# A Flamingo layer pair on one core: new structures for both attentions, the experts and the opening, all at once

### What does this kernel compute?

```python
def attention0(q_in, ctx, group_prob, mask):
    q, k, v = heads(q_in @ wq + bq), heads(ctx @ wk + bk), heads(ctx @ wv + bv)
    logits = einsum('bhqd,bhkd->bhqk', q, k) / sqrt(8) + (1 - mask)[:, None] * -1e9
    attn = softmax(logits) * group_prob[:, None]
    return merge(einsum('bhqk,bhkd->bhqd', attn, v)) @ wo + bo

def experts0(x):
    scores, idx = top_k(x @ Wg + bg, 2)
    comb = (one_hot(idx, 8) * softmax(scores)[..., None]).sum(axis=1)
    h = einsum('td,edf->etf', tokens, W1) + b1[:, None]
    y = einsum('etf,efd->etd', where(even, gelu(h), silu(h)), W2) + b2[:, None]
    return einsum('te,etd->td', comb, y)

def attention1(q_in, ctx, mask):        # mask is (1, 1, 256, 1601)
    scores = where(mask == 0, -1e9, einsum(q, k) / sqrt(8))
    return merge(einsum(softmax(scores), v)) @ wo.T + bo

def experts1(x):
    logits = (x @ w_red) @ normalised(wg).T
    idx, score = argmax(softmax(logits)), max(softmax(logits))
    return (gelu(x @ w1[idx] + b1[idx]) @ w2[idx] + b2[idx]) * score

x = x + tanh(g_xattn[0]) * attention0(layernorm(x), ctx, side, mask0)
x = x + tanh(g_ffn[0])   * experts0(layernorm(x))
x = x + tanh(g_xattn[1]) * attention1(layernorm(x), ctx, mask1)
x = x + tanh(g_ffn[1])   * experts1(layernorm(x))
```

### Which lines change?

Every phase is written anew; only the fallback for the second attention, for another mask, stays.

- Opening: constants and the queries of layer 0 move into the phase that makes keys and values; one chunk of 512 query rows is done with every second context batch.
- First attention (`weighed_attention`): no hardware loop; the keys of a head are split in two halves of 801 that lie in partitions 0 to 47 and 64 to 111, each multiplied by its own copy of the queries into its own PSUM banks; pieces are turned three at a time ahead of the multiplication with the values; GpSimd makes the mask term, and x and its row statistics stay in SBUF.
- Second attention (`late_attention`): scores are made twice. Once as before, only for the minimum of a row, and once with keys as rows and queries as columns, with the minimum put in as three more rows of the contraction and the mask added by a matmul with the identity. The exponential of these is multiplied with the values as it is, and the row sum comes from a column of ones in the values; nothing of 128x128 is turned but the result.
- Experts: lists of the tokens in each slot are made by matmuls; each slot is gathered by one indirect DMA and its result scattered by another while other slots compute; the first matrix is multiplied with its output turned, so that activations are not turned; a copy of the slot's first matrix is made by VectorE. In the tail of layer 0 GpSimd normalises. In layer 1 the two gate matrices are multiplied into one.

```diff
+                def turn_x(i):
+                    if isinstance(i, int) and i == 0:
+                        pe.wait_ge(ident_made, 1)
+                    pe.wait_ge(normed_made, i + 1)
+                    pe.wait_ge(v_out, i * (2 * VC) + 3)
+                    for j in range(TPC):
+                        last = nc.tensor.transpose(turn_ps[:, j * P:(j + 1) * P], normed[:, j], ident[:])
+                    last.then_inc(turned, 1)
+
+                def project(i):
+                    pe.wait_ge(v_out, i * (2 * VC) + VC + 1)
+                    nc.tensor.matmul(query_ps, wq[:], x_t[:], start=True, stop=True).then_inc(q_made, 1)
...
+                            if (s, l) == (1, 0):
+                                turn_x(i)
+                            if (s, l) == (1, 1):
...
+                                elif (s, v) == (1, 3):
+                                    pe.wait_ge(scaled_made, i + 1)
+                                elif s == 1:
+                                    pe.wait_ge(v_out, b * VC + v)
+                                else:
+                                    pe.wait_ge(v_out, held(b * VC + v - 1))
                                 for kt in range(4 * v, min(4 * v + 4, KT)):
-                                    last = nc.tensor.matmul(v_ps[0:width(kt), v % 2, kt % 4, :],
+                                    last = nc.tensor.matmul(v_ps[0:width(kt), PLACE[s][v] % 2, kt % 4, :],
                                                             ctx_t[:, s, kt * P:kt * P + width(kt)], wv[:], start=True, stop=True)
...
+def late_attention(nc, kept, w, layer, k_stack, v_rows, q_stack, x_rows, x_new_rows, first, late):
...
+    ident, gates = kept["ident"], kept["gates"]
+    KROWS = ROWS + 3
+    UB = QT * H
+    SB = NG * KT
+    TSTEPS, TUNITS, TGROUPS = B * SB, B * UB, B * NG
+    AHEAD = 44
+    LAG = 2
+    KRING = 4
+    PRING = 3
+    SLOTS = 3
+    FAR = 2.0 ** 100
...
+                    def unit(n):
+                        b, g, k, qt, par = unit_at(n)
+                        if n % UB == 0:
+                            pe.wait_ge(queries_in[b % KRING], (b // KRING + 1) * 4 * 16)
+                            pe.wait_ge(keys_in[b % KRING], (b // KRING + 1) * 12 * 16)
+                        s = free_slot("unit", n)
+                        rows = slice(par * 64, par * 64 + ROWS)
+                        nc.tensor.matmul(a_ps[:, s, 0:KEYS], queries[rows, b % KRING, g, k, qt * P:(qt + 1) * P],
+                                         keys[rows, b % KRING, g, k, 0:KEYS], start=True, stop=True).then_inc(scored, 1)
...
+                    def score(t):
+                        b, g, kt = t // SB, t // KT % NG, t % KT
+                        r = b % KRING
+                        if t == 0:
+                            pe.wait_ge(ones_in, 2 * KRING * 16)
+                        if t % SB == 0:
+                            pe.wait_ge(low_in[b % 2], (b // 2 + 1) * 6 * 16)
+                        if t >= 2:
+                            pe.wait_ge(exped, t - 1)
+                        for k in range(2):
+                            for par in range(2):
+                                rows = slice(par * 64, par * 64 + KROWS)
+                                nc.tensor.matmul(b_ps[:, t % 2, par, k, :], keys[rows, r, g, k, kt * P:(kt + 1) * P],
+                                                 queries[rows, r, g, k, :], start=(k == 0), stop=False)
+                        if t == 0:
+                            pe.wait_ge(away_t_made, 2)
+                        for par in range(2):
+                            for half in range(2):
+                                at, to = slice(half * 64, half * 64 + 64), (half + par) % 2 * 64
+                                last = nc.tensor.matmul(b_ps[to:to + 64, t % 2, par], ident_b[at, at],
+                                                        away_t[at, par, kt, None, :].broadcast_to([64, 2, QT * P]), start=False, stop=True)
+                        last.then_inc(lifted, 1)
+
+                    def value(t):
+                        b, g, kt = t // SB, t // KT % NG, t % KT
+                        m = key_width(kt)
+                        if t % SB == 0:
+                            pe.wait_ge(values_made, b + 1)
+                        if kt == 0 and t:
+                            pe.wait_ge(o_out, t // KT)
+                        pe.wait_ge(exped, t + 1)
+                        for j in range(HG):
+                            last = nc.tensor.matmul(o_ps[32 * j:32 * j + DH + 1, 0:QT * P], values_1[0:m, b % 2, g, kt, j, :],
+                                                    prob[0:m, t % PRING, j // 2, j % 2, :], start=(kt == 0), stop=(kt == KT - 1))
+                        last.then_inc(valued, 1)
...
+                    def score(t):
+                        m = key_width(t % KT)
+                        act.wait_ge(lifted, t + 1)
+                        if t >= PRING:
+                            act.wait_ge(valued, t - PRING + 1)
+                        nc.scalar.activation(prob[0:m, t % PRING].rearrange("p r k q -> p (r k q)"),
+                                             b_ps[0:m, t % 2].rearrange("p r k q -> p (r k q)"), ACT.Exp, scale=-1.0).then_inc(exped, 1)
+
...
+                    def unit(n):
+                        b, g, k, qt, par = unit_at(n)
+                        if n % UB == 0 and b >= 2:
+                            dve.wait_ge(parted, b - 1)
+                        dve.wait_ge(scored, n + 1)
+                        dve.nop(nofuse=True)
+                        nc.vector.tensor_tensor_reduce(waste[:, n % (SLOTS + 1)], a_ps[:, slot_of("unit", n), 0:KEYS], away[:, qt], 1.0, 3e38,
+                                                       ALU.add, ALU.min, lowest[:, b % 2, qt, par, g, k:k + 1]).then_inc(masked, 1)
...
+def weighed_attention(nc, kept, w, k_stack, v_rows, q_stack, x_rows, x_new_rows):
...
+    ident, gates = kept["ident"], kept["gates"]
+    GT = 8
+    HALF = -(-S2 // 2)
+    WIDE = 2 * HALF
+    CUTS = ((0, BANK), (BANK, HALF))
+    ORDER = (0, 1, 8, 2, 3, 9, 4, 5, 10, 6, 7, 11, 12)
+    GROUP = ((0, 3), (3, 6), (6, 9), (9, KT))
+    NA, NV = GT, KT - GT
...
+    def walk(unit=None, turn=None, value=None, collect=None, turn_o=None, rows=None, project=None, measure=None, unit_late=False):
...
+        for n in range(AHEAD):
+            if unit:
+                unit(n)
+        for q in range(4 * TSTEPS + 4):
+            step, j = divmod(q, 4)
+            if unit and not unit_late and q + AHEAD < TUNITS:
+                unit(q + AHEAD)
+            if turn and step < TSTEPS:
+                for pos in range(*GROUP[j])[:TRING]:
+                    turn(step * KT + pos)
+            if step and j == 1 and turn_o:
+                turn_o(step - 1)
+            if step and j == 2 and step % NG == 0 and rows:
+                rows(step // NG - 1)
+            if step and j == 3 and step % NG == 0 and project:
+                project(step // NG - 1)
+            if value and 0 < q <= 4 * TSTEPS:
+                was, i = divmod(q - 1, 4)
+                for pos in range(*GROUP[i]):
+                    value(was * KT + pos)
+            if turn and step < TSTEPS:
+                for pos in range(*GROUP[j])[TRING:]:
+                    turn(step * KT + pos)
+            if unit and unit_late and q + AHEAD < TUNITS:
+                unit(q + AHEAD)
+            if step and j == 3 and step % NG == 0 and measure:
+                measure(step // NG - 1)
+            if step and j == 0 and collect:
+                collect(step - 1)
+
...
-                        normalise(n + 2)
-                    dve.wait_ge(high_made, n + 1)
-                    nc.vector.tensor_tensor(rest[:, n % 2], scaled[:, n % 2], part[:, n % 2, 0], ALU.subtract).then_inc(rest_made, 1)
-                lowest(NC - 1)
+                        pe.wait_ge(masked, n)
...
+                    pe.wait_ge(out_by_act if by_act(kt) else out_by_dve, outs(n))
+                    for j in range(HG):
+                        last = nc.tensor.matmul(o_ps[32 * j:32 * j + DH, 0:P], values[0:m, g, kt, j * DH:(j + 1) * DH],
+                                                turned_sb[0:m, n % NPT, j * P:(j + 1) * P], start=(pos == 0), stop=(pos == KT - 1))
...
+                def push_away(i):
+                    b, qt = divmod(i, QT)
+                    pool.wait_ge(mask_in, 16 * (i + 1))
+                    if b:
+                        pool.wait_ge(masked, (b - 1) * UNITS + (qt + 1) * NG * HG)
+                    nc.gpsimd.tensor_scalar(away[:, qt, 0:S2], mask[:], -1e9, 1e9, ALU.mult, ALU.add).then_inc(away_made, 1)
...
+                def unit(n):
+                    step, j = divmod(n, HG)
+                    b, qt, g = where(step)
+                    u = n % UNITS
...
+                    dve.wait_ge(scored, n + 1)
+                    dve.nop(nofuse=True)
```

(151 more changed lines are left out.)

1208 lines of the change are left out of this document (906 added, 302 removed).

### What did one profiled run look like?

The page is one execution under the profiler, slowest core; times in us unless marked ns, Lnnn a source line. Parts: engine busy times, 40 slices in busy tenths (PEclk is TensorE's granted clock), DMA queues, the critical chain, the costliest instruction groups (busy, mean ns, idle before and its releaser), DMA issues. The chain is left out here.

```text
span 4090.4 us, 94422 instructions
## 1 busy us (share of the span) xinstructions
PE 3478.5 (85%) x31789; PEld 1916.2 (47%) x31790; DVE 2484.2 (61%) x4948; ACT 2305.8 (56%) x4025; POOL 1473.2 (36%) x817
## 2 busy tenths in 40 slices
PE   7928999999999999999999982594699999999454
PEld 4614555555555555555555542472244444444233
DVE  5746667666766667666766753365555457746434
ACT  4526667666766667666766750472455456746211
POOL 4505555555655555555555543205000000000022
PEclk9958999999999999999999995796667579958777
DMA  6953222122221222122212204113211011101312
GB/s 219 310 149 61 63 69 53 45 57 65 53 60 47 60 71 49 39 61 70 52 38 64 65 12 149 52 51 93 76 25 28 22 25 37 36 21 27 91 48 65
DMA packets 284747, 273.66 MB, mean 67 GB/s; under 512 B 79632, under 2 KB 248368, under 8 KB 284464
## 3 DMA queue, kind: packets, MB, share of 16 engines
q1 hardware_dynamic: 270960, 240.08, 22.2%
q10 hardware_dynamic: 7360, 16.81, 1.2%
q0 software_dynamic: 6144, 12.60, 1.1%
HBM read 187.02 MB, written 82.34 MB: 66 GB/s over the span
## 5 line engine op out<-in xcount | busy, mean ns | idle before, releaser
L676 POOL TENSOR_TENSOR attention_prob<-attention_prob,attention_side 128x1024 f32<-128x1024 f32 x512 | 1149.8, 2246 | 950.8 <-ACT attention_prob L762 950.8
L821 DVE CUSTOM_DVE_ANT_0 attention_prob<-attention_s_ps,attention_away 128x1601 f32<-128x1601 f32 x512 | 934.7, 1826 | 321.6 <-PE attention_s_ps L698 297.6
L717 PE MATMUL attention_t_ps<-ident,attention_prob 128*128 128x128 f32 (+1 forms) x6656 | 1113.2, 292 | 0.0
L773 ACT COPY attention_turned_sb<-attention_t_ps 128x512 f32<-128x512 f32 x1024 | 601.8, 588 | 617.9 <-PE attention_t_ps L717 617.9
L717 PEld LDWEIGHTS attention_t_ps<-ident,attention_prob 128*128 128x128 f32 (+1 forms) x6656 | 727.9, 144 | 358.9 <-issue 354.1
L762 ACT ACTIVATE attention_prob<-attention_prob,attention_lowest 128x1601 f32<-128x1601 f32 x512 | 836.9, 1635 | 24.6 <-DVE attention_lowest L821 24.6
L736 PE MATMUL attention_o_ps<-attention_turned_sb,attention_values 128*8 128x128 f32 x13312 | 679.2, 277 | 3.6 <-DVE attention_turned_sb L835 3.6
L835 DVE TENSOR_TENSOR attention_turned_sb<-attention_t_ps,attention_side_t 128x512 f32<-128x512 f32 (+1 forms) x640 | 441.8, 690 | 282.1 <-PE attention_t_ps L717 263.3
L698 PE MATMUL attention_s_ps<-attention_keys,attention_queries 48*128 48x512 bf16 (+1 forms) x2048 | 462.4, 347 | 87.0 <-issue 43.7
L821 DVE CUSTOM_DVE_ANT_0 attention1late_prob<-attention1late_s_ps,attention1late_away 128x449 f32<-128x449 f32 x512 | 319.7, 625 | 194.9 <-PE attention1late_s_ps L698 174.3
L717 PE MATMUL attention1late_t_ps<-ident,attention1late_prob 128*128 128x128 f32 (+1 forms) x2048 | 432.2, 347 | 0.0
(11 more groups left out here) (192 smaller groups left out, 2863.4 us busy)
## 6 DMA issues: line engine op xcount, KB each, us to landing
attention_mask<-in_mask SPq DMA_DIRECT2D x32, 800.5 KB, 5.1
k_stack<-context_part SPq DMA_DIRECT2D x48, 400.2 KB, 6.3
attention_keys<-k_stack SPq DMA_DIRECT2D x128, 150.1 KB
attention_side<-in_side SPq DMA_DIRECT2D x32, 512.0 KB, 6.2
v_rows<-context_v_stage SPq DMA_DIRECT2D x16, 832.0 KB, 5.6
attention_values<-v_rows SPq DMA_DIRECT2D x64, 208.0 KB, 2.5
attention_keys<-k_stack SPq DMA_DIRECT2D x128, 100.1 KB
context_ctx_t<-in_ctx_t ACTq DMA_DIRECT2D x14, 800.5 KB, 7.7
```

Of the source, the lines that this page charges most:

```text
L676: nc.gpsimd.tensor_tensor(prob[:, slot, 0:GT * P], prob[:, slot, 0:GT * P], side[:, qt], ALU.mult).then_inc(weighted, 1)
L717: last = nc.tensor.transpose(t_ps[0:m, (s * KT + pos) % NBANK, j * P:(j + 1) * P], prob[:, (s * HG + j) % NSLOT, kt * P:kt * P + m], ident[:])
L773: nc.scalar.copy(turned_sb[0:m, (s * KT + pos) % NPT], t_ps[0:m, (s * KT + pos) % NBANK]).then_inc(out_by_act, 1)
L821: nc.vector.tensor_tensor_reduce(prob[:, (s * HG + j) % NSLOT], scores(u), away[:, qt], 1.0, 3e38, ALU.add, ALU.min, lowest[:, u:u + 1]).t ...
```

### How fast was the old version?

| | |
|---|---|
| median, lowest, highest of three runs | 3975.01, 3969.01, 4175.49 us |
| span of the profiled execution | 4090.4 us |
| PE, DVE, ACT, POOL busy | 85%, 61%, 56%, 36% |
| first attention: first and last score matmul | 303.9 and 2412.9 us |
| experts of layer 0: first slot matmul, first fetch | 2596.9, 2790.3 us |
| second attention: first and last score matmul | 2903.3 and 3791.8 us |
| last fetch of the experts of layer 1 | 4080.6 us |
| DMA | 273.66 MB, mean 67 GB/s |

### What was predicted before the run?

TensorE was taken to bound both attentions, chains of waits the rest. Gains of 230 to 260, 400, 190 and 50 us made 870 to 900 off 3975, some lost to the clock: 3110 us, 8 in 10 within 2930 to 3320.

### Did it help?

New time over old: 0.7297, so faster.

The changed kernel took 2896.14 us (median of four runs, 2894.33 to 2898.68). Against the kernel before on the same chips the ratio is 0.7297, with a 95% interval of 0.7282 to 0.7311. Executions of the kernel before fall into two groups, 3968 to 3975 us and 4090 to 4175 us, the slower ones at a lower mean granted clock (0.85 to 0.86 against 0.89, where it was recorded); the ratio goes by the faster ones, and the profiled execution, 4090.4 us, is of the slower.

A forecast was written before the change was run, and what follows sets the result against it.

The forecast's parts named there:

- the term that was mis-sized: First attention: split scores overlapping, 14.3 to 14.8 us a step, about 1870 us instead of 2125, 230 to 260 gained.
- the step that failed: First attention: turning and products with the values stay, 62.6 and 39.4 us in 128 us; turning by threes adds some.
- The floor that the prediction named next: First attention: after TensorE, ScalarE's 12 us a step is the next limit.
- the prediction's 400: Second attention: turning, 432 us of TensorE, and copies out go; about 500 us instead of 900, 400 gained.
- the prediction's row: Experts: profile row of 96 serial indirect DMA fetches at 953 ns, to move under the slots with as many scatters.

### Why was the prediction right in its direction, and too small in its size?

**Direction and time.** The forecast was a faster kernel, 3110 us with a range of 2930 to 3320. It took 2896.14 us: faster, but 34 us below the low end and 214 below the forecast. The main cause of the outcome is that both attentions, which TensorE bounds, need less TensorE time and keep it supplied: with the old first attention put back alone the kernel took 3485.39 us (589 more), with the old second attention alone 3414.88 us (519 more, in one execution at a low clock, of which more below). By the traces the two stages gave 547 and 452 of the 1193.5 us between the profiled executions.

The prediction took its stage lengths from a profiled execution of 4090.4 us and subtracted the gains from a median of 3975.01, which is 115 us shorter. Against the median the whole gain is 1079 us. The first attention gave 547 of it, some 300 more than forecast; that leaves 532 for all the rest, where 640 were forecast.

**First attention: the term that was mis-sized.** The forecast was 230 to 260 us, nearly all from score matmuls that run in two halves side by side, with "some" for the order and the loop. It gave more than twice that: a step takes 1595 / 128 = 12.5 us, not 14.3 to 14.8. Its parts, measured:

- *Order of turning and multiplying.* With one piece turned and one multiplied by turns, all else new, the kernel took 3114.05 us: 218 us. This is the step that failed: the prediction said that the turnings and the value products stay, as fixed work (62.6 and 39.4 us in 128 us), and put no number on turning by threes. A piece costs TensorE 0.92 us by turns and 2.23 / 3 = 0.74 in threes, so those times contained a price for each change between the two. With two changes a piece in the one order and two in three pieces in the other, 0.18 us per piece make about 0.13 us a change, an estimate from the two timelines. The Trainium skill, page "TensorEngine Tiling (Array Packing)", section "Key Properties", says that a change of the tiling mode, not merely of the tile, drains the array. The trace agrees that changes cost time, here between turnings, which use all 128 columns of the array, and value products of 8 columns each; that it is the drain and nothing else was not isolated.
- *Halves side by side.* With both halves on the same rows the kernel took 3024.46 us: 128 us, and 173 where TensorE has no slack. A unit's scores take 0.85 us so and 0.52 side by side. The mechanism was forecast rightly. Its size was put too high: 2 us a step would be 256 us, and four units save 4 x 0.33 = 1.3 us a step.
- *No loop.* Writing out the old first attention's loop took 3485.39 to 3400.28 us: 85 us, for stops of about 3.5 us at each turn and a half clock just after. The prediction had put no number on it.
- *The rest*, 113 us: 93 lie in the stage, with waits at the end of each query block (47 us in three small chains and for VectorE's minimum), now spread among other work, and a clock of 0.97 that became 0.99; 20 lie around it. It was seen in the traces, not tried.

With order and halves both undone the kernel took 3287.47 us (391 more, as the two cost more together than one by one), TensorE 100% busy at full clock in its steady part. The floor that the prediction named next, ScalarE's 12 us a step, is in fact nearly reached, with TensorE at 97% and ScalarE and VectorE at 88%.

**Second attention: right in the work, silent on the clock.** The forecast was 500 us in place of 900; by the profiles it took 450 in place of 902. The turnings and copies went, as said. But the old stage was long not for its work alone: it ran at a granted clock of 0.74, the new one at 0.96. At full clock the old code did 963 to 979 matmuls in 100 us and the new code 1158, so that their 6880 and 4864 matmuls make some 710 and 420 us: about 290 us are less work, less than the 400 forecast. The rest depends on the clock of the execution. It was about 160 us in the profiled ones and about 220 in the run with the old stage put back, where the stage took 962 us at 0.68. In the median execution of the kernel before, the stage was probably shorter: 1079 less 547, 175 for the experts and 19 for the opening leaves some 340 us for it, an estimate that takes the other stages to be as in the profile. So the gain of 452 is an upper reading, and the prediction's 400, added to the median, may well have been too much.

What makes the clock low in the old stage is settled only in part. All twelve falls to half clock seen in its two traces came at a stop of 1.1 to 1.2 us at the end of a batch. But making TensorE stop for copies in the new stage, up to 1.9 us at a time, lowered the clock only to 0.91 to 0.93 and cost 87 us in all; it was back at full within 12 us, where the old stage stayed at half for up to 124. The Trainium skill, page "TensorE: Matmul & The Clock Gate", section "A second HAM failure mode: psum-queue depth-cycling", describes a kernel in which small idle times between groups of matmuls switch the clock back and forth. The trace agrees that short stops come with falls, 0.91 to 0.93 with 68 us of stops and 1.00 without them; the long stretches at half clock stay open.

**Experts: near in sum, wrong in a part.** 190 us were forecast, and by the traces the two stages gave 92 and 83. The serial indirect DMAs are what went, by the traces: before, 64 scatters stood one after another from 2509.7 to 2590.4 us, ahead of the first slot. From the end of an attention to the first slot 151 us became 77 in layer 0 and 124 became 72 in layer 1; from the end of the slots to the next stage 113 became 90, and to the end of the kernel 50 became 19. The forecast that two indirect DMAs hold a slot near 2.2 us did not come: 72 slots took 193 us before and 199 after, 2.7 each. In 100 us of them in the kernel after, GpSimd's groups are:

```profile
L1892 POOL DMA_INDIRECT y_rows<-experts_y_out,experts_target x39 | 38.8, 994 | 11.9 <-issue 10.7 <-DVE experts_y_out L2268 1.2
L1887 POOL DMA_INDIRECT experts_rows_in<-normed_rows,experts_token x39 | 38.6, 989 | 11.9 <-issue 11.3 <-PE experts_t_ps L1981 0.6
```

Each indirect DMA takes it 0.99 us and 0.3 more before it, 2 x 1.3 = 2.6 us a slot, which is the pace of the slots (39 in 100 us). Two times 953 ns, the prediction's row, leave only 0.3 of its 2.2 us for both gaps together. GpSimd thus had no free time there, but no run tested that it is the limit.

**Opening: wrong.** 50 us were forecast from queries hidden under the context, 19 came. The stage had almost nothing to hide them under: TensorE was busy 181.8 of 182 us in the context part of the kernel before (27 to 209 us). The same part with the queries in it took 243 us (14 to 257), 61 more, of which TensorE was busy in 29 and stood in 32, nearly all for VectorE's part of the keys:

```profile
L298 PE MATMUL context_k_ps<-context_ctx_t,context_wk 128*128 128x512 f32 x192 | 105.3, 691 | 44.3 <-DVE context_rest L432 30.1 <-DMA context_bq<-in_bq 14.2
```

### What carries over to other kernels?

When an engine is busy all the time, look at how its kinds of work follow each other before taking their times as fixed: here three pieces at a time in place of one saved 218 us with the same instructions. Ask of a stage that should take in other work whether its bounding engine has any free time (the opening had 0.2 us in 182). And read the granted clock of a stage beside its length: a time at clock 0.7 is not the work that the stage needs, and it can differ from one execution to the next (902 and 962 us here). Windows at full clock tell the work, and stage lengths should be subtracted from the time of the execution in which they were read.

### What did the runs show of the hardware that was not expected?

- A change between full-width turnings and narrow value products cost TensorE about 0.13 us, an estimate from 0.92 us a piece by turns and 0.74 in threes, and hides in durations that hardly change (290 ns mean before, 277 after).
- Four score matmuls of 1602 columns in all take 0.85 us on one set of rows and 0.52 us when they alternate between partitions 0 to 47 and 64 to 111.
- The old second attention, TensorE busy 94 to 98% of 100 us windows, ran them at clocks from 0.52 to 1.00. The falls came at stops of 1.1 to 1.2 us, and half clock lasted up to 124 us; with stops of up to 1.9 us in the new stage the clock was back at full within 12 us.
- The turns of a hardware loop stopped TensorE for about 3.5 us each with nothing to wait for (45.0 us in 13 stops).
